# Gating and router with the small weights stationary and 512 token columns moving, placed between other products

### What is the reference?

```python
# third block: w = weight[adapter_ids]; h = einsum('bsi,boi->bso', x, w), then
gate_logits = jnp.einsum('bsh,he->bse', h, gate_w)          # 8 experts
top_vals, top_idx = jax.lax.top_k(gate_logits, 2)
probs = jax.nn.softmax(top_vals, axis=-1)
onehot = jax.nn.one_hot(top_idx, 8)
w_e = jnp.einsum('bsk,bske->bse', probs, onehot)
expert_out = jnp.einsum('bsh,eho->bseo', h, expert_w)       # all 8 experts, dense
x = x + jnp.einsum('bseo,bse->bso', expert_out, w_e)
# fourth block, first part: gate, up and down product with LoRA, 1376 features
def lora_add(base, inp, A, B):
    t = jnp.einsum('bri,bni->bnr', A[0][lora_indices], inp)
    return base + jnp.einsum('bor,bnr->bno', B[0][lora_indices], t) * 0.5
gate = lora_add(x @ W_gate.T, x, A_gate, B_gate)
up = lora_add(x @ W_up.T, x, A_up, B_up)
act = jax.nn.silu(gate) * up
down = lora_add(act @ W_down.T, act, A_down, B_down)
# fourth block, second part, on c = down
y = c @ W_base.T + b_base
z = jnp.einsum('bth,erh->bter', c, lora_A[active])           # 4 experts of rank 8
contribs = jnp.einsum('bter,eor->bteo', z, lora_B[active]) * 2.0
logits = (c @ router_W.T + router_b)[..., active]
alpha = jax.nn.softmax(jnp.log(prior + 1e-12) + logits, axis=-1)
x = x + y + jnp.einsum('bteo,bte->bto', contribs, alpha)
```

### What was edited?

The gating is done per half instead of per batch: the gate weights (8 columns) are stationary, and the 512 tokens of four batches move. ScalarE copies the 8 x 512 logits to `lt`, which lies in the buffer `g`, and TensorE transposes them back to tokens on partitions. The gather into `g` now waits for the second of these transposes. The first half's gating is issued inside the adapter loop, the second half's after the second expert product; the last `turn_h` comes after the first expert product. The split of the second expert's weights moves behind the gating on ScalarE and VectorE. The router and `z` product in `base` is turned in the same way, starts on each quarter of `c` as it is split, and its transposes and those of `zz` are placed between the four base products of the half. VectorE's mask on the LoRA down sum waits for the last matmul into `PT` instead of the last matmul of the chunk.

```diff
+    zs = h2[0:ZL, 0, :]
+    lt = g[0:EXPERTS, 0:2 * HALF].rearrange("p (h n) -> p h n", h=2)
...
         pool.wait_ge(idx_ready, 2)
+        pool.wait_ge(g_t, 2)
         pool.indirect_dma_start(out=g[:, :], out_offset=None, in_=io["lora3"],
...
-        def gates(b):
-            pe.wait_ge(ct_lo, b + 1)
+        def gates(h):
+            pe.wait_ge(ct_lo, (h + 1) * HT)
             pe.wait_ge(wg_ready, 2)
-            need(pe, g_cp, b - 1)
             for q, (a, w_) in enumerate(PARTS):
                 for c in range(CH):
-                    mm = pe.matmul(bank(6 + b % 2)[:, 0:EXPERTS], ct[:, b, a, c, :], wg[:, w_, c * EXPERTS:(c + 1) * EXPERTS],
+                    mm = pe.matmul(bank(6 + h)[0:EXPERTS, :], wg[:, w_, c * EXPERTS:(c + 1) * EXPERTS], ct[:, h * HT:(h + 1) * HT, a, c, :],
                                    start=(q == 0 and c == 0), stop=(q == 2 and c == CH - 1))
             mm.then_inc(pe_g, 1)
+        def turn_gates(h):
+            pe.wait_ge(g_out, h + 1)
+            for t in range(HT):
+                mm = pe.transpose(bank(6 + h)[:, t * EXPERTS:(t + 1) * EXPERTS], lt[:, h, t * P:(t + 1) * P], ident[0:EXPERTS, 0:EXPERTS])
+            mm.then_inc(g_t, 1)
...
-            if b >= 2:
-                gates(b - 2)
-        turn_h(NB - 1)
-        gates(NB - 2)
-        gates(NB - 1)
+            if b == HT + 1:
+                gates(0)
+            if b == HT + 2:
+                turn_gates(0)
...
-                pe.wait_ge(g_cp, NB)
+                pe.wait_ge(g_cp, 2)
+            if e == 0:
+                pe.wait_ge(ct_lo, b + 1)
...
                 product(e, b)
+                if e == 0 and b == 0:
+                    turn_h(NB - 1)
+                if e == 0 and b == 1:
+                    gates(1)
+                if e == 0 and b == 2:
+                    turn_gates(1)
...
-                pe.matmul(bank(PT), w, a_s[0:n, k % 2, b, :], start=(first and q == 0), stop=(last and q == 2))
+                mm = pe.matmul(bank(PT), w, a_s[0:n, k % 2, b, :], start=(first and q == 0), stop=(last and q == 2))
+            if last:
+                mm.then_inc(pt_mm, 1)
...
-            pe.wait_ge(c_lo, (h + 1) * CH)
-            for t in range(HT):
+            for c in range(CH):
+                pe.wait_ge(c_lo, h * CH + c + 1)
                 for q, (a, b) in enumerate(PARTS):
-                    for c in range(CH):
-                        mm = pe.matmul(bank(PZ)[:, t * ZL:(t + 1) * ZL], ct[:, h * HT + t, a, c, :], rat[:, b, c * ZL:(c + 1) * ZL],
-                                       start=(q == 0 and c == 0), stop=(q == 2 and c == CH - 1))
-            mm.then_inc(z_mm, 1)
-            for t in range(HT):
+                    mm = pe.matmul(bank(PZ)[0:ZL, :], rat[:, b, c * ZL:(c + 1) * ZL], ct[:, h * HT:(h + 1) * HT, a, c, :],
+                                   start=(q == 0 and c == 0), stop=(q == 2 and c == CH - 1))
+            mm.then_inc(z_raw, 1)
+
+            def weighted(t):
                 for q, (a, b) in enumerate(PARTS):
                     for c in range(CH):
                         pe.matmul(bank(PD + t), ct[:, h * HT + t, a, c, :], wb[:, b, c * D_MODEL:(c + 1) * D_MODEL],
                                   start=(q == 0 and c == 0), stop=False)
+            weighted(0)
+            pe.wait_ge(z_out, h + 1)
+            for t in range(HT):
+                mm = pe.transpose(bank(PZ)[:, t * ZL:(t + 1) * ZL], zs[:, t * P:(t + 1) * P], ident[0:ZL, 0:ZL])
+            mm.then_inc(z_mm, 1)
+            weighted(1)
+            weighted(2)
             pe.wait_ge(z_ready, h + 1)
...
             mm.then_inc(z_t, 1)
+            weighted(3)
...
-            weights(b + 2)
+            if b + 2 <= NB:
+                weights(b + 2)
             if b >= 1:
                 turned_h(b - 1)
+            if b == HT + 2:
+                logits_out(0)
         turned_h(NB - 1)
+        logits_out(1)
+        weights(NB + 1)
...
+            act.wait_ge(z_raw, h + 1)
+            hi(zs, bank(PZ)[0:ZL, :], z_out)
...
-            dve.wait_ge(d_mm, (h + 1) * CHUNKS)
+            dve.wait_ge(pt_mm, h + 1)
```

More of the change, by code:

```diff
@@ L1171, in tail @@
     a_land, e_land, w3_land, stored = pair("a_land"), pair("e_land"), pair("w3_land"), sem("stored")
-    x_t, x_hi, x_lo, pe_p, h_cp, h_t, ct_hi, ct_lo, pe_g, g_cp, w_hi, w_lo = (
-        sem(n) for n in ("x_t", "x_hi", "x_lo", "pe_p", "h_cp", "h_t", "ct_hi", "ct_lo", "pe_g", "g_cp", "w_hi", "w_lo"))
+    x_t, x_hi, x_lo, pe_p, h_cp, h_t, ct_hi, ct_lo, pe_g, g_out, g_t, g_cp, w_hi, w_lo = (
+        sem(n) for n in ("x_t", "x_hi", "x_lo", "pe_p", "h_cp", "h_t", "ct_hi", "ct_lo", "pe_g", "g_out", "g_t", "g_cp", "w_hi", "w_lo"))
     wg_ready, number_ready, top_step, gap_ready, exp_ready, weight_ready, e_mm, e_acc = (
@@ L1182, in tail @@
     td_mask, td_hi, td_lo, o_mm, c_hi, c_lo = (sem(n) for n in ("td_mask", "td_hi", "td_lo", "o_mm", "c_hi", "c_lo"))
-    z_mm, z_chain, z_exp, z_ready, z_t, zt_hi, zt_lo, b_mm, out_add, xb = (
-        sem(n) for n in ("z_mm", "z_chain", "z_exp", "z_ready", "z_t", "zt_hi", "zt_lo", "b_mm", "out_add", "xb"))
+    pt_mm, z_raw, z_out, z_mm, z_chain, z_exp, z_ready, z_t, zt_hi, zt_lo, b_mm, out_add, xb = (
+        sem(n) for n in ("pt_mm", "z_raw", "z_out", "z_mm", "z_chain", "z_exp", "z_ready", "z_t", "zt_hi", "zt_lo", "b_mm", "out_add", "xb"))
     block = ctx.enter_context(nc.Block())
@@ L1368, in lora_in @@
                 mm.then_inc(t_mm, 1)
+        turn(0)
+        turn(1)
+        for b in range(NB):
+            if b + 2 < NB:
+                turn(b + 2)
+            adapted(b)
+            if b >= 1:
+                turn_h(b - 1)
+            if b == HT + 1:
+                gates(0)
+            if b == HT + 2:
+                turn_gates(0)
         for e in range(EXPERTS):
@@ L1499, in turned_h, with logits_out @@
             hi(ct[:, b, 0, :, :].rearrange("p c n -> p (c n)"), bank(4 + b % 2), ct_hi)
+        def logits_out(h):
+            act.wait_ge(pe_g, h + 1)
+            hi(lt[:, h, :], bank(6 + h)[0:EXPERTS, :], g_out)
         turned(0)
@@ L1669, in turned_h, with gated @@
             lo(flat(b, 1), bank(4 + b % 2), flat(b, 0), ct_lo)
[L1671 to L1677, removed]
+        def gated(h):
+            dve.wait_ge(g_t, h + 1)
+            part = logit[:, h * HT:(h + 1) * HT, :]
+            dve.tensor_copy(part, bank(6 + h)[:, 0:HT * EXPERTS].rearrange("p (t e) -> p t e", t=HT)).then_inc(g_cp, 1)
+            dve.wait_ge(g_cp, h + 1)
+            for b in range(h * HT, (h + 1) * HT):
+                top(dve.max(best[:, b, :], logit[:, b, :]))
+                dve.max_index(which[:, b, :], best[:, b, :], logit[:, b, :]).then_inc(top_step, 1)
+                steps[0] += 1
         def rows_of():
@@ L1706, in _ @@
                 rows_of()
-            if b >= 2:
-                gated(b - 2)
-            weights(b + 2)
+            if b + 2 <= NB:
+                weights(b + 2)
             if b >= 1:
                 turned_h(b - 1)
+        gated(0)
         turned_h(NB - 1)
-        gated(NB - 2)
-        gated(NB - 1)
+        gated(1)
+        weights(NB + 1)
         dve.wait_ge(top_step, steps[0])
```

### Where does the old version spend its time?

How to read it: one execution, slowest core, us unless ns; L and a number is a source line. 1 busy time by engine, 2 the same in 40 slices (tenths; PEclk the granted TensorE clock), 3 DMA queues, 4 the chain that set the end, 5 groups by cost and what they waited for, 6 DMA issues and landing times. The chain is left out here.

```text
span 1846.8 us, 26646 instructions
## 1 busy us (share of the span) xinstructions
PE 1762.0 (95%) x9657; PEld 1517.5 (82%) x9657; DVE 1237.3 (67%) x2484; ACT 887.5 (48%) x2206; POOL 844.3 (46%) x830
## 2 busy tenths in 40 slices
PE   4999999999999999999999997798899999999998
PEld 3888888888888888888888885687678887888786
DVE  8788888888888888888888785753644444332322
ACT  5566666666666666666666653432521112322321
POOL 5777777677777677777777770410100001000000
PEclk9999999999999999999999999899989999999997
DMA  7333323333333333332332220630611111220210
GB/s 255 113 102 99 109 92 100 107 93 105 101 95 107 99 105 96 99 107 94 101 105 86 79 91 18 229 137 22 261 54 46 46 35 37 84 69 17 69 57 23
DMA packets 58499, 172.88 MB, mean 94 GB/s; under 512 B 14160, under 2 KB 14800, under 8 KB 54272
## 3 DMA queue, kind: packets, MB, share of 16 engines
q1 hardware_dynamic: 40608, 126.15, 20.1%
q0 software_dynamic: 17760, 45.02, 8.2%
HBM read 164.80 MB, written 6.31 MB: 93 GB/s over the span
## 5 line engine op out<-in xcount | busy, mean ns | idle before, releaser
L448 ACT ACTIVATE att_pt<-att_ps 128x512 fp32r<-128x512 f32 x320 | 191.3, 598 | 305.3 <-PE att_ps L339 305.2
L323 PE MATMUL att_ps<-att_w,att_x_pk 128*128 128x512 f32 (+1 forms) x1536 | 304.0, 348 | 25.7 <-DVE att_w L550 17.7
L550 DVE TENSOR_TENSOR att_pt<-att_ps,att_pt 128x512 fp32r<-128x512 f32 x320 | 220.9, 691 | 132.3 <-ACT att_pt L448 132.1
L288 POOL DMA_INDIRECT att_v_raw<-in_v_cache,att_idx_all x256 | 266.0, 1039 | 77.9 <-issue 77.9
L332 PE MATMUL att_ps<-att_kt,att_qt 128*128 128x320 f32 x1536 | 288.3, 323 | 3.8 <-DVE att_qt L550 3.8
L288 POOL DMA_INDIRECT att_k_raw<-in_k_cache,att_idx_all x256 | 250.9, 980 | 71.8 <-issue 68.5
L323 PEld LDWEIGHTS att_ps<-att_w,att_x_pk 128*128 128x128 f32 x1536 | 239.1, 192 | 54.1 <-issue 20.1
L345 PE MATMUL att_ps<-att_pt,att_v 128*128 128x512 f32 x960 | 279.8, 400 | 3.5 <-DVE att_pt L550 3.5
L332 PEld LDWEIGHTS att_ps<-att_kt,att_qt 128*128 128x128 f32 x1536 | 227.9, 190 | 4.2 <-DVE att_qt L550 4.0
L490 ACT ACTIVATE att_prob<-att_prob,att_low 128x640 f32<-128x640 f32 x256 | 211.2, 825 | 23.4 <-DVE att_low L634 23.4
L634 DVE CUSTOM_DVE_ANT_0 att_prob<-att_ps,att_mask 128x640 f32<-128x640 f32 x256 | 208.6, 815 | 1.4 <-PE att_ps L332 1.4
(11 more groups left out here) (284 smaller groups left out, 2647.6 us busy)
## 6 DMA issues: line engine op xcount, KB each, us to landing
att_x_pk<-x_scr SPq DMA_DIRECT2D x62, 512.0 KB, 3.9
att_mask<-mask_scr SPq DMA_DIRECT2D x64, 320.0 KB, 3.6
att_w_raw<-in_w_all SPq DMA_DIRECT2D x56, 320.0 KB, 2.9
raw<-in_w SPq DMA_DIRECT2D x20, 768.0 KB, 4.3
mid_m_raw<-in_mask SPq DMA_DIRECT2D x8, 1024.0 KB, 4.9
raw<-in_w_exp SPq DMA_DIRECT2D x8, 1024.0 KB, 4.8
att_k_raw<-in_k_cache,att_idx_all POOLq DMA_INDIRECT x256
att_v_raw<-in_v_cache,att_idx_all POOLq DMA_INDIRECT x256, 2.7
```

The source lines that it names most:

```text
L288: pool.indirect_dma_start(out=raw[:, t % 2, k, :], out_offset=None, in_=rows, in_offset=bass.IndirectOffsetOnAxis(ap=idx_all[:, t, k:k + 1 ...
L323: mm = pe.matmul(ps[:, out:out + n], x_pk[:, t % 2, a, k, :], weights(t, b, col + k * n, n), start=(i == 0 and k == 0), stop=(i == 2 and k ...
L448: act.activation(out, src, ACT.Copy).then_inc(done, 1)
L550: dve.tensor_tensor(out, src, high.bitcast(F32), ALU.subtract).then_inc(done, 1)
```

### How long did it take before?

| | before |
|---|---|
| median of 3 runs | 1849.09 us (1843.57 to 1849.52) |
| profiled execution, its own time | 1848.6 us |
| its span | 1846.8 us |
| mean granted TensorE clock | 0.974 of full speed |
| TensorE matmul busy | 1762.0 us (95%) |
| TensorE weight load busy | 1517.5 us (82%) |
| VectorE busy | 1237.3 us (67%) |
| ScalarE busy | 887.5 us (48%) |

### What happened to the run time?

Change in run time: -1.7%.

The changed kernel takes 1814.26 us (median of 4 runs, 1812.17 to 1816.95) against 1847.01 us of the kernel before: a ratio of 0.9825, 95% interval 0.9801 to 0.9848, or 32.3 us of 1847. (With one more run than was known when the prediction was made, the kernel before stands at 1847.01 us and not at 1849.1.)

A forecast was written before the change was run, and what follows sets the result against it. The prediction took TensorE to set the end of the tail. Gating 10, first router 4 and the end 13 us sum to 27; 1849.1 - 27 = 1822 us, range 1811 to 1834.

The forecast's parts named there:

- The price of a matmul: Tail on TensorE: 512 moving columns cost 0.232 us each, 8 gating columns 0.16, 36 router columns 0.17, nearly the same price.
- Gating, 10 us: Tail's gating: first expert product starts near 1338.7 instead of after 1350.86; with earlier weights about 10 us off the path.
- First router, 4 us: First half's router: 6.3 us become 2.8 plus 0.6 of transposes, wait for split of z covered; about 4 us gained.
- The end, 13 us: Last stage: LoRA down wait of 2.2 us goes, router 9.56 to about 3, other waits and clock recover; about 13 us.
- the quarters of c: At the end, taking c one at a time was to hide 1 us of splitting.
- the z wait: At the end, the wait for z was to be hidden, gaining another 1.4 us.
- The way to slower: Late LoRA-row gather stalls TensorE some 20 us, half clock follows, 15 us more of slow columns: 1857 us; slower given 0.02.

### Why the prediction held, and where it was too low

The forecast was 1822 us and 27 us gained, in a range of 1811 to 1834; measured were 1814.3 us and 32.3 us gained. The chance of 0.95 was on faster, and it is faster by 1.8%, with an interval of 1.5 to 2.0%.

The main cause of the gain is that thin matmuls were replaced by wide ones, a quarter as many, and that the clock no longer falls within the thin ones and stays low behind them. With the router alone back to 48 matmuls of 36 columns in each half, the changed kernel took 1825.0 us, 9.8 us more by the ratios, of which 1.4 is a wait for the last quarter of c that came back with them. With the gating back to 8 columns, its old place and the early gather, it took 1825.2 us, 9.4 us more; the early gather alone cost 2.8 us and the old place alone 1.3, neither clear of its interval, which leaves, as an estimate, some 5 us for the columns. The turned router in its old order cost 5.2 us, most of it waits on other engines that the new order hides, and the late mask on the LoRA down sum 0.7 us by the ratios, also unresolved. Undone one at a time the parts add up to some 24 of the 32 us. Each ratio is uncertain by 3 to 5 us, and no run puts the old LoRA mask and the thin router back together, so what the parts are worth jointly is not shown.

**The price of a matmul** (the forecast took 512 columns at 0.232 us, 8 columns at 0.16 and 36 at 0.17 to be nearly the same price). The wide price held: 12 turned gating matmuls took 2.77 us, 12 of the router 2.79. The thin prices were averages over both levels of the clock. In the kernel before, 38 router matmuls of the first half at the upper level and 39 of the second half at the lower one took (chain of waits, cut to 1684.9 to 1689.2 and to 1816 to 1824 us)

```profile
1685.12 4.15 PE tl_ps L1439 x38
1815.79 8.33 PE tl_ps L1439 x39
```

which is 0.109 and 0.214 us each; 12 gating matmuls took 1.52 us at the upper level and 24 took 5.28 at the lower, 0.127 and 0.22. At the upper level 48 thin router matmuls would thus take 5.2 us (an estimate from the 0.109) against 2.8 and 0.4 of transposes for the turned ones, 2 us saved per half; they took 6.18 to 9.56, and what lies above 5.2 is the clock. "TensorE: Matmul & The Clock Gate" of the Trainium skill, section "Back-to-back issue gap", says that in a stream of weight loads and matmuls both set the spacing; the traces agree: with a load of 128 stationary columns each, 36 moving columns cost almost half as much as 512 at the same clock.

**Gating, 10 us**: held, at 9.4 by the ratios and 11 by the stage lengths (247.4 us before; 236.4, the mean of four profiles with the new gating). The first expert product was to start 53.6 us after the tail's start instead of 65.8; it started 56.8 us after it in the profile of the changed kernel and 50.4 to 52.4 in three others with the same gating. The profile of the changed kernel alone showed a gain of 7.2 us: in it a gather of adapter weights on the chain took 7.35 us, where two of the other three have 5.4, the first half's gating 4.51 instead of 2.8 to 2.9 in the three, and the last adapter product 5.42 instead of 2.96 to 4.53. That the weights land earlier since the large gather is out of the way also held: with the gather early again they took 11.7 us to land, and the kernel 2.8 us longer, which the intervals do not settle. The order ahead of the products is worth only about 1 us, if any (1816.9 us with all gating ahead).

**First router, 4 us** (the router and the base product of the first half): this term was too small. It counted 3 us of matmuls and the wait for the split of z, and left out what thin matmuls do to the clock of the work behind them. Between the router's start and the first addition the stage went from 22.6 to 16.0 us, 6.6 us: 3.0 router, 1.4 wait, and 2.1 us in the base product, whose 48 matmuls went from 13.48 to 11.38 us. This was in the profile before, where nothing waits ahead of the first router:

```profile
1685.12 6.18 PE tl_ps L1439 x48
1691.30 13.48 PE tl_ps L1445 x48
```

**The end, 13 us** (from the last down product to the last additions): every term had the right sign, and three were too small; the stage gave 15.4 us in all. The wait before the LoRA down product gave 2.2 as said; the router 6.4; the base product 2.2 where the forecast's sum holds about 1 for it; the LoRA down product 1.8 and not 1; the quarters of c 1.4 and not 1; the z wait 1.4. The forecast had thin matmuls and the gaps ahead of them keep the clock low. More exactly, the clock was back at its upper level ahead of the thin router (granted 1.00 from 1812.4 to 1815.5 us) and fell again within it, to 0.50 for 13.5 us. With the 2.2 us wait put back alone, the 12 matmuls behind it took 4.5 us instead of 2.8, and the wide router behind them was at full clock: that wait accounts for the LoRA down product, and thin matmuls for the fall behind it. With thin matmuls and the 1.4 us wait for the quarters of c put back, the router took 7.4 us and the base product 12.6 instead of 11.4. Before, with the 2.2 us wait as well, they took 9.6 and 13.6: the clock fell sooner, 1 us into the router instead of 3.2, and stayed low for twice as long. Why it did is not shown.

**The way to slower** (TensorE waits some 20 us for the late gather) did not happen: the gather was issued at 1356.5, landed 11.4 us later at 1367.9, and its first reader ran at 1372.1, so nothing waited for it. A load of expert weights now meets it there and takes 10.1 us, and no expert product waits for that either.

The terms together are 11 + 6.6 + 15.4 = 33 us, with the gating from the mean of four profiles. One term the forecast did not have: the first down chunk of the second half, 15 matmuls behind the first base stage, took 6.49 us before and 3.70 in the changed kernel. In five kernels with the changed base stage it took 3.7 us four times and 6.2 once, and 5.2 in the two whose base stage was altered, so some 2 us of it seem to be the change's, by the clock again. The second LoRA-in product (5.70 us, as in one other kernel, against 7.3 before and in the five others) is not: that 1.6 us is luck of the two profiles. Against both stand the long gating stage of the changed kernel's profile and a start of its tail 2 us later. So the forecast fell short by some 5 us, nearly all of it in its terms for the first router and the end (2.6 and 2.4 us too small), and more than half of that where the clock behind thin matmuls or a wait had been counted at nothing or too low.

### What carries over to other kernels?

Where a matmul has few moving columns and 128 stationary ones, consider swapping the operands, and charge the thin form twice: for its own time, and for the clock that it and the wide matmuls behind it lose, which the profile shows in their mean duration. A mean price per matmul can mix two clock levels; read it at one level before comparing. Look at what a short chain on other engines waits for: the last matmul it reads is often not the last one issued, and independent matmuls between two of its steps hide it. Before crediting a change with a stage's gain, take the stage's length from several kernels that share the stage; here one stage took 233.8 to 240.2 us in four of them.

### What did the runs show of the hardware?

- A stretch of 48 matmuls of 36 columns, with TensorE busy without a stop, let its clock fall to the lower level (1.2 GHz): granted 1.00 in the 10 us ahead of it, 0.72 in its 7.05 us, and 0.89 in the 13.1 us of wide matmuls behind it. It fell within such a stretch all four times that one is in a profile, twice with a wait of 1.4 us ahead (granted 1.00 through it) and twice with none.
- A matmul of 36 columns with its own load of 128 stationary columns took 0.109 us at the upper clock level and 0.214 at the lower; one of 512 columns 0.227 to 0.234 at the upper.
- A wait of 2.2 us was enough, in the run that put it back, for the 12 matmuls behind it to take 4.52 us instead of 2.81. Waits of the same kind did not always cost this: after 2.77 us without work the 24 LoRA-in matmuls took 5.70 us in two profiles and 7.3 in the six others.
- A load of 1 MB of expert weights that took 4.7 us with the gather of LoRA rows out of the way took 10 to 11.7 us beside it.
